# One wide Exp per key tile in local attention, and the QKV weights loaded as f32 and cast on VectorE

**Profile.** One profiled execution on the slowest core, in us unless ns is written; L12 is line 12 of the kernel. 1 busy time (PEld: TensorE's weight loads), 2 busy tenths in 40 slices (PEclk: granted clock), 3 DMA queues, 4 the chain that ended last, 5 costly groups with the idle time before them and its releaser, 6 DMA issues.

```text
span 4647.0 us, 43673 instructions; the slowest of 8 cores (4627.3 to 4647.0 us)
## 1 busy us (share of the span) xinstructions
PE 3200.1 (69%) x11488; PEld 1083.4 (23%) x11488; DVE 1512.3 (33%) x3019; ACT 1056.8 (23%) x1433; POOL 339.5 (7%) x433
## 2 busy tenths in 40 slices
PE   3656666676536677777579599466777775785795
PEld 1212121121112222222134143122222221331341
DVE  1322322222324444343511422244443444124313
ACT  0022425445211222222111110112222221111111
POOL 0000000000012200000010010222000000110010
PEclk9866677787667755555689699676555566886896
DMA  4110000000030000000142041101000011422232
GB/s 115 21 16 0 0 0 1 0 1 0 26 92 19 11 13 1 1 1 10 20 74 46 1 76 25 33 18 23 1 1 1 1 19 23 70 43 68 44 58 59
DMA packets 52865, 119.57 MB, mean 26 GB/s; under 512 B 5884, under 2 KB 6140, under 8 KB 50576
## 3 DMA queue, kind: packets, MB, share of 16 engines
q0 software_dynamic: 43120, 82.93, 11.5%
q1 hardware_dynamic: 9504, 33.85, 2.2%
HBM read 174.07 MB, written 16.78 MB: 41 GB/s over the span
## 4 chain that ended last, share of the span: by engine, by line
PE 54%; DVE 14%; ACT 14%; issue 10%; DMA 7%; DVEq 1%; ACTq 0%; POOLq 0%; POOL 0%; SPq 0%
PE PS L1414 7%; PE PS L1374 6%; PE PS L1383 6%; ACT AR L1103 5%; PE PS L863 4%; PE PS L1005 3%; PE PS L606 3%; ACT AR L588 3%; PE PS L560 3%; PE PS L1080 3%; DMA AR<-fqkv 2%; PE PS L654 2%; PE PS L1094 2%; PE PS L917 2%; PE PS L958 1%
## 5 line engine op out<-in xcount | busy, mean ns | idle before, releaser
L1374 PE MATMUL PS<-AR 128*128 128x512 bf16 (+1 forms) x1408 | 555.6, 395 | 128.3 <-DVE AR L1356 64.4
L1383 PE MATMUL PS<-AR 128*128 128x512 bf16 (+1 forms) x1408 | 554.4, 394 | 0.0
L1103 ACT ACTIVATE AR<-PS 128x512 bf16<-128x512 f32 x448 | 267.6, 597 | 802.3 <-PE PS L1094 620.3
L588 ACT ACTIVATE AR<-PS 128x1024 bf16<-128x1024 f32 x320 | 310.1, 1021 | 320.1 <-PE PS L560 200.5
L1080 PE MATMUL PS<-AR 64*128 64x512 bf16 x448 | 233.3, 592 | 157.5 <-ACT AR L1103 108.8
L1414 PE MATMUL PS<-AR 128*128 128x512 bf16 (+1 forms) x1408 | 322.7, 384 | 4.5 <-ACT AR L1390 3.7
L1397 DVE SCALAR_TENSOR_TENSOR AR<-PS,FBIA,AR 128x512 bf16<-128x512 f32 (+1 forms) x176 | 132.1, 751 | 586.3 <-PE PS L1383 364.4
L560 PE MATMUL PS<-AR 64*128 64x512 bf16 x640 | 202.1, 496 | 130.5 <-ACT AR L588 83.8
L1136 PE MATMUL PS<-AR 128*65 128x512 bf16 x448 | 241.7, 631 | 40.3 <-DVE AR L1119 40.3
L863 PE MATMUL PS<-AR 128*128 128x512 bf16 x512 | 163.1, 491 | 140.8 <-DMA AR<-fqkv 116.4
L606 PE MATMUL PS<-AR 128*65 128x512 bf16 x640 | 222.0, 475 | 44.1 <-DVE AR L593 44.1
(11 more groups left out here) (162 smaller groups left out, 3367.5 us busy)
## 6 DMA issues: line engine op xcount, KB each, us to landing
AR<-fw1p POOLq DMA_DIRECT2D x176, 256.0 KB, 3.8
AR<-fw POOLq DMA_DIRECT2D x42, 256.0 KB, 3.9
XT<-xt SPq DMA_DIRECT2D x8, 1024.0 KB, 23.6
xin_spill<-XT SPq DMA_DIRECT2D x8, 1024.0 KB, 15.9
AR<-rot SPq DMA_DIRECT2D x16, 512.0 KB, 3.8
XT<-xin_spill POOLq DMA_DIRECT2D x32, 256.0 KB, 4.2
out_xt<-XT SPq DMA_DIRECT2D x32, 256.0 KB, 2.3
AR<-fqkv POOLq DMA_DIRECT2D x16, 384.0 KB, 4.8
```

The source lines that it names most:

```text
L588: return eng.activation(out=pt[:, 0:1024], in_=bank(sb, 0, 1024), func=AF.Exp)
L1103: return eng.activation(out=pt[:, side * 512:(side + 1) * 512], in_=bank(2 + side, 0, 512), func=AF.Exp)
L1374: return eng.matmul(out=bank(ch, 0, 512, 0, hcs), lhsT=w[:, 0:hcs], rhs=h2n_t(dc)[:, ch * 512:(ch + 1) * 512], start=(dc == 0), stop=(dc = ...
L1383: return eng.matmul(out=bank(2 + ch, 0, 512, 0, hcs), lhsT=w[:, 0:hcs], rhs=h2n_t(dc)[:, ch * 512:(ch + 1) * 512], start=(dc == 0), stop=( ...
```

**Timings so far.**

- time, median of 2 runs: 4648.51 us (4647.32 to 4649.7)
- the profiled execution: 4648.9 us; span of its slowest core 4647.0 us
- TensorE busy (matmul): 3200.1 us, 69%
- VectorE busy: 1512.3 us, 33%
- ScalarE busy: 1056.8 us, 23%
- local attention, first layer (1616 to 2196 us): TensorE 429.68, VectorE 233.25, ScalarE 166.90 us busy of 580.00; granted clock 0.50
- the same, second layer (3224 to 3800 us): TensorE 428.26, VectorE 230.44, ScalarE 165.52 us busy of 576.00; granted clock 0.50

**Task.**

```python
def _layer(x, wqkv, qs, ksc, wo, lg, lb, w1, b1, w2, b2):   # DEPTH = 2
    h = shift_token(x)
    qkv = h @ wqkv                       # 1024 -> 3 * 512
    q, k, v = map(to_heads, split(qkv))  # 8 heads of 64
    q, k = rotary_xpos(l2norm(q) * qs, l2norm(k) * ksc)
    o = local_attention(q, k, v)         # windows of 512; each query sees the 512 keys before it
    x = x + o @ wo
    h = layernorm(shift_token(x)) * lg + lb
    a, g = split(h @ w1 + b1)
    return x + (a * gelu(g)) @ w2 + b2

def local_attention(q, k, v):
    sim = einsum('bhwid,bhwjd->bhwij', bq, bk)
    mask = (i < j) | (i > j + WINDOW) | (j == -1)
    attn = softmax(where(mask, -inf, sim))
    return einsum('bhwij,bhwjd->bhwid', attn, bv)
```

**Modification.** Each block of QKV weights is loaded as f32 on SyncE's queue into the arena's space for Q, K and V (free at that time), and VectorE casts it to bf16 into the place where the weights lay before. In program order these loads stand ahead of the loads of the rotary tables on SyncE, and the casts ahead of the copies that build the shifted input (`hT`) on VectorE. In pass S2 the two Exps of a key tile (128x512 each, one for each head) become one of 128x1024 over both banks; the probabilities of both heads have one name in place of two, so masks and memsets of both heads, and both products with V, follow that one name.

```diff
+    fqs_t = lambda dc: ar[:, o_qT + dc * 3072: o_qT + dc * 3072 + 3072].bitcast(F32)
+    for dc in range(DC):
+        def ld(eng, dc=dc):
+            return eng.dma_start(out=fqs_t(dc),
+                                 in_=fqkv_d[l, dc * 128:(dc + 1) * 128, :])
+        B.emit("Q", ld, dma="q_fqs",
+               writes=(f"fqs.{dc}", "r_qT", "r_kT", "r_v"), tag=f"{L}ldqs{dc}")
+    for dc in range(DC):
+        def cst(eng, dc=dc):
+            return eng.tensor_copy(out=wqkv_t(dc, 0, 1536), in_=fqs_t(dc))
+        B.emit("V", cst, reads=(f"fqs.{dc}", "r_qT", "r_kT", "r_v"),
+               writes=(f"fqkv.{dc}", "r_wqkv", "r_w1b0", "r_w1b1", "r_w1b2",
+                       "r_wqspare"), tag=f"{L}cqs{dc}")
...
-    for dc in range(DC):
-        def ld(eng, dc=dc):
-            return eng.dma_start(out=wqkv_t(dc, 0, 1536),
-                                 in_=fqkv_d[l, dc * 128:(dc + 1) * 128, :])
-        B.emit("G", ld, dma="g_fqkv", writes=(f"fqkv.{dc}", "r_wqkv", "r_w1b0", "r_w1b1", "r_w1b2", "r_wqspare"), tag=f"{L}ldqkv{dc}")
...
-    PTFK = [("f2pt0a", "f2pt0b"), ("f2pt1a", "f2pt1b")]
+    PTFK = ["f2pt0", "f2pt1"]
...
+            def ex(eng, pt=pt):
+                return eng.activation(out=pt[:, 0:1024], in_=bank(2, 0, 1024),
+                                      func=AF.Exp)
+            B.emit("S", ex, reads=("ps2", "ps3"), writes=(ptk, "r_tail"),
+                   tag=f"{L}s2e.{hp}.{w}.{tj}")
             for side in range(2):
-                def ex(eng, pt=pt, side=side):
-                    return eng.activation(out=pt[:, side * 512:(side + 1) * 512],
-                                          in_=bank(2 + side, 0, 512), func=AF.Exp)
-                B.emit("S", ex, reads=(f"ps{2 + side}",),
-                       writes=(ptk[side], "r_tail"),
-                       tag=f"{L}s2e.{hp}.{w}.{tj}.{side}")
                 for (r, mk) in masks:
...
-                    B.emit("V", vmask, reads=(ptk[side],) + CR,
-                           writes=(ptk[side], "r_tail"),
+                    B.emit("V", vmask, reads=(ptk,) + CR, writes=(ptk, "r_tail"),
...
+            for side in range(2):
                 if ka > 0:
                     B.emit("V", lambda eng, pt=pt, side=side, ka=ka: eng.memset(
                         pt[:, side * 512:side * 512 + ka * 128], 0.0),
-                        writes=(ptk[side], "r_tail"), tag=f"{L}pz0.{hp}.{w}.{tj}.{side}")
+                        writes=(ptk, "r_tail"), tag=f"{L}pz0.{hp}.{w}.{tj}.{side}")
...
-                B.emit("T", pv, reads=(f"fv.{tj}", ptk[side], "r_v"),
-                       writes=(f"ps{nb}",), tag=f"{L}pv.{h}.{w}.{tj}")
+                B.emit("T", pv, reads=(f"fv.{tj}", ptk, "r_v"), writes=(f"ps{nb}",),
+                       tag=f"{L}pv.{h}.{w}.{tj}")
```

More of the change, by code:

```diff
@@ L177, in build_program @@
                   "g_cst", "g_wa", "g_fqkv", "g_fwo", "g_w2", "g_w1p0", "g_w1p1",
-                  "g_w1p2", "g_xin"]:
+                  "g_w1p2", "g_xin", "q_fqs"]:
             sems[s] = stk.enter_context(nc.semaphore(s))
@@ L818, in vones @@
         return eng.memset(vv[:, :, :, 64:65], 1.0)
-    B.emit("V", vones, writes=tuple(f"fv.{tt}" for tt in range(TT)), tag=f"{L}vones")
-    for dc in range(DC):
-        def ld(eng, dc=dc):
-            return eng.dma_start(out=wqkv_t(dc, 0, 1536),
-                                 in_=fqkv_d[l, dc * 128:(dc + 1) * 128, :])
-        B.emit("G", ld, dma="g_fqkv", writes=(f"fqkv.{dc}", "r_wqkv", "r_w1b0", "r_w1b1", "r_w1b2", "r_wqspare"), tag=f"{L}ldqkv{dc}")
+    B.emit("V", vones,
+           writes=tuple(f"fv.{tt}" for tt in range(TT)) +
+           ("fqs.4", "fqs.5", "fqs.6", "fqs.7"), tag=f"{L}vones")
     for hh in range(2):
@@ L1124, in s2stage @@
                         pt[:, side * 512 + (kb + 1) * 128:side * 512 + 512], 0.0),
-                        writes=(ptk[side], "r_tail"), tag=f"{L}pz1.{hp}.{w}.{tj}.{side}")
+                        writes=(ptk, "r_tail"), tag=f"{L}pz1.{hp}.{w}.{tj}.{side}")
         def s2pv(tj):
```

**Effect.** Run time went down by 1.0%.

| | before | after |
|---|---|---|
| all runs, median (lowest to highest) | 4672.36 us (4642.64 to 4840.81, 23 runs) | 4636.39 us (4596.95 to 4731.52, 24 runs) |
| ratio of undisturbed runs, 95% interval | | 0.990 (0.9862 to 0.9938) |
| profiled execution, span of its slowest core | 4648.9, 4647.0 us | 4650.75, 4649.2 us |

The change makes the kernel 1.0% faster; the predicted 4562 us stood for 1.9%. In some executions of either kernel some cores show a lower granted clock and take longer: the ratio leaves these out, and of the profiled execution of the changed kernel, where four cores lost 30 to 60 us in the last stage (granted clock 0.74 to 0.78, against 0.81 to 0.82 on the others) and the other four some 30 us before the first QKV matmul, I read the stages and not the span.

The account below looks back on a forecast made before the run. The prediction took local attention to be bound by a ring of waits rather than one engine: 4648 - 110 (attention) + 26 (load) = 4564 us. It predicted 4562 us, range 4500 to 4620.

Parts of the forecast that it names:

- the ring: Local attention: a key tile's 3.22 us turn is bound by successive waits; the second Exp idles 0.88 us for VectorE's first-head mask.
- the name: Local attention: the second Exp waits for VectorE's mask of the first head, since both write `r_tail`; 0.88 us idle.
- The count of 168 turns: Local attention: some 168 of 224 turns are bound by waits; the others hide behind pass S1 or end a pair.
- two masks and two memsets in a row, an estimate of 0.6 to 1.7 us: Local attention: VectorE's path after the wide Exp, estimated from the 0.88 us of one head.
- TensorE's path: Local attention, after the wide Exp: 0.14 us signalling, 0.61 us scores of both heads, 2 to 8 subtraction matmuls at 0.12 us.
- 0.65 us less than before: Local attention: each bound turn falls from 3.22 us to 2.3 to 2.7 us.
- 110 us: Local attention, both layers: total gain, from 168 turns at 0.65 us each.
- the way to a slower kernel: One name for both heads delays V products and next scores, attention gains nothing, serial loads cost 50 us: 4700 us; chance 0.04.
- 26 us of loss: QKV weight load: last cast and input copies come after it, costing about 9 and 17 us in the layers.
- Eight f32 blocks in a row: QKV weight load on SyncE's queue: 5.3 us each and 0.5 us between, about 46 us, no better than before.
- one cast behind the last block: QKV weight load: only the last cast, with the input copies, follows the load; part of 26 us lost.
- a higher granted clock: Local attention: a denser TensorE might be granted more clock, giving more gain; no size given.

**Why the gain was half of what was forecast.**

**Main cause of the measured outcome.** Local attention fell by 57 us over the two layers because both heads' Exps now stand together, with no VectorE pass between them; the new weight load took 20 us back. With both Exps merely issued one after the other in the old kernel, unmerged, attention fell by 28 us a layer, to 560 us, the same as with the one wide Exp. The wait behind it comes from one bookkeeping name, `r_tail`, that Exps, masks and memsets all write: when they only read it, in the old kernel, attention fell from 588 to 497 us a layer and the kernel took 0.958 of its time.

**Right: the ring and the name.** The prediction said that a key tile's turn (from one tile to the next) of 3.22 us is a ring of waits in which the second head's Exp waits for the first head's mask and memset because of the common name. The change of order and the freed name both show it. The count of 168 turns that the ring binds was right as well: 24 pairs of heads with six and 8 pairs with three.

**Wrong: "two masks and two memsets in a row, an estimate of 0.6 to 1.7 us".** This is the step that failed. The prediction made a turn one Exp of 1.02 us and then the longer of two paths, TensorE's scores and subtractions or these masks and memsets on VectorE: 2.3 to 2.7 us, 0.65 us less than before (TensorE's path by its own terms gives 2.0 to 2.7 us). VectorE's path was mis-sized. From the end of one wide Exp to the start of the next the changed kernel spends up to 2.05 us (turn of 3.07 less Exp of 1.02). In a turn of 2.92 us it is 1.89 us, of which masks and memsets are 1.04 us (0.24, 0.24, 0.28, 0.28), and 0.85 us are the gaps before, between and after the four. Four of the six turns of a usual pair (eight key tiles) are ended by VectorE. The estimate had neither room for so many gaps nor, at its upper end, for memsets of 384 columns (0.38 us each). With the memsets left out (one run) the turns were 2.20 to 2.84 us, a sum of 15.1 us against 17.0 with them and 19.5 before: what the prediction had promised was there, and VectorE's chain held it. So 168 turns gained about 0.39 us each and not 0.65 (24 x 2.47 us and 8 x 0.87 us), 66 us in place of 110; longer pair ends, which the prediction put at nothing, took some 8 us of that.

**Overlooked: what the wide Exp and its one name cost.** The prediction named this only as the way to a slower kernel: one name for both heads delays the product with V and the next scores. It did not make the kernel slower, but it shows once the common name is freed: the kernel with two Exps and two names then needs 497 us a layer, and the one with a wide Exp and one name 540 us. Two waits of TensorE are longer in it. The product with V waits for the memsets of both heads, 39.6 us in the first layer against 8.0 us (for masks) with two names. And the next scores wait for the end of the whole wide Exp, 31.7 us against 10.4 us with two Exps. The second wait comes with the width and not with a memset: with the memsets left out the changed kernel still needed 518 us a layer, with 39.0 us of this wait, and with two Exps in the changed order the old kernel had 11.0 us of it. Two Exps with one name were not run, so how the 43 us divide is not shown.

**What merging saves by itself.** One Exp of 1024 columns takes 1024 ns, two of 512 columns 597 ns each, so 170 ns a tile if they ran apart. The Trainium skill, page "ScalarE: Activation LUTs", section "What ACT_TABLE_LOAD costs", gives 186 ns and 0.833 ns for each column with immediate scale and bias, by which I estimate 612 and 1039 ns; the trace agrees within 16 ns. None of the 170 ns reached the attention stage: after the order was changed, attention lasted 560 us with and without merging. The six turns of a usual pair were 0.5 us shorter merged (17.0 against 17.6 us), but its turn with pass S1, its end and the next start were 0.4 us longer.

**The load: size nearly right, terms wrong.** 26 us of loss were forecast (9 us in the first layer, 17 in the second), 20 us came (9.4 and 10.6). That the sum came near is partly luck, for its terms were wrong in opposite directions. Eight f32 blocks in a row were estimated at 46 us; in the second layer they took 34 to 36 us (2866.9 to 2902.8 us on one core), against some 43 us for the casting transfers, and in the first, behind the spill, 48 to 53 us. The forecast put one cast behind the last block; there were eight, 8.40 us, because each waits for all eight loads, which were recorded first and write region names that every cast reads. With each cast recorded behind its own load, and those names read by the last one only, the load stages fell by 7 to 8 us each. Casts and copies stand 16.2 us long behind the last block (8.40 and 7.8 us). The Trainium skill, page "DMA: Bandwidth & Descriptors", section "SWDGE vs HWDGE vs iDMA", says that only GpSimd's path casts during a transfer. No run here tries a cast on another queue; the VectorE casts of 960 ns each are what this kernel pays for loading on SyncE's.

**No more clock.** The prediction left room for a higher granted clock in a denser attention. It stayed at 0.50 (1.2 GHz): TensorE was busy 434.90 of 588 us before, and 403.07 of 497 us with the name freed, at 0.50 both times.

**Left open.** Two Exps with the name freed together with the better load were not run, nor were copies ahead of casts, so how their gains add is not shown.

**What to carry to other kernels.**

When an engine waits for one that does not produce its input, look for the name or buffer that asks for the wait before making the instruction wider; here the freed name was worth 92 us a layer; the wider instruction gave nothing beyond the change of order, and with the name freed the kernel that had it needed 43 us a layer more. When a step joins two others into one, add up the whole chain that now follows it, with every gap, and compare it with the other path turn by turn. In a helper like this one, which waits for a transfer queue's count as recorded so far, a consumer waits for every load recorded before it, and for the last writer of every region name that it reads: record it behind its own load, with its own names alone.

**What the runs showed of the hardware that was not expected.**

- Two Exps of 128x512 with no wait between them overlap: 1.08 us for the pair with the name freed, against 1.29 us with a wait between them (order alone changed), 0.60 us for each by itself and 1.02 us for one of 128x1024. Two masks likewise: 0.35 us together without a wait, 0.56 us with one.
- A plain load of a 768 KB f32 block on SyncE's queue landed in 4.3 us (median), the casting load of the same block on GpSimd's in 4.8 us, though it wrote half the bytes. Part of this is other traffic: the last four casting loads of the second layer, with no table load beside them, took 4.4 to 4.5 us on core 0, the f32 loads there 4.1 to 4.4 us.
- After VectorE's last memset the wide Exp started 0.31 us later, in five steps of about 0.05 us of its queue, although all else that it needed was done 0.5 us before.
